# A four-layer graph network on one core: roots and sums moved between engines in three layers, a reordered setup, and a split sum beside the third layer's first pass

### Which function is being tuned?

```python
def _layernorm(x, axis=-1, eps=1e-05):
    m = jnp.mean(x, axis=axis, keepdims=True)
    v = jnp.var(x, axis=axis, keepdims=True)
    return (x - m) / jnp.sqrt(v + eps)

h = jnp.maximum(_layernorm(x), 0.0)
x = x + L0(h, src, dst, Wq, Wk, Wv, Wres)     # attention over edges, plus h @ Wres.T for all nodes
h = jnp.maximum(_layernorm(x), 0.0)
x = x + L1(h, edges, edge_attr_16, W, edge_w, b)   # (h @ W)[src] * (attr @ edge_w), summed by dst, + b
h = jnp.maximum(_layernorm(x), 0.0)
x = x + L2(...)
h = jnp.maximum(_layernorm(x), 0.0)
x = x + relu(gcn_conv(h, edges, W3, b3))      # degree**-0.5 on both ends, self loops

# L2, by node:
h = layer_norm(h, ln1_g, ln1_b)
ft = h @ W_attn                               # e = sum(ft[src]*ft[dst])/4, softmax by dst, weighted sum, elu
p = relu(h @ W_pool + b_pool)                 # segment maximum pm of p[src]
gate = sigmoid((h @ W_gself + pm @ W_gneigh + b_gate) @ W_gr + b_gr)
h2 = (elu(agg) * gate) @ W_hr + b_hr + h
h2 = layer_norm(h2, ln2_g, ln2_b)
out = elu(h2 @ W_si + b_si) + h2
```

### Which lines change?

In the setup the target indices are loaded first, the weights are loaded by ScalarE's queue, the split of the biases comes after the edge tables, and degree**-0.5 is computed on ScalarE and VectorE instead of GpSimd. In l0m the sum x0 + residual is made by an identity product of 512 columns in TensorE's accumulation, and ScalarE copies it out. In l1 the roots of the edge rows go to ScalarE and VectorE, the multiplication by ln1_g of l1n goes from VectorE to GpSimd, and x2 is added by two products of 512 columns instead of eight of 128. In l2n all roots go to ScalarE and VectorE; y comes back by eight transposes, and VectorE adds x2 in a step of its own. The gate's tanh moves from the pass to one call in s2. The second pass of layer 2 adds xe by one product of 512 columns. The phases touched get new orders `AT`; l0n, s0 and layer 3 are not changed.

```diff
@@ setup
-                g.tensor_tensor(tabs[:, 3, :], count[:, :], halfl[:, :], ALU.pow).then_inc(dinv_ready, 1)
+                act.activation(count_log[:, :], count[:, :], ACT.Ln).then_inc(guessed, 1)
+                act.activation(guess[:, :], count_log[:, :], ACT.Exp, scale=-0.5).then_inc(guessed, 1)
+                act.activation(guess2[:, :], guess[:, :], ACT.Square).then_inc(guessed, 1)
+                ch.link(v.scalar_tensor_tensor(out=guess2[:, :], in0=guess2[:, :], scalar=-0.5, in1=count[:, :],
+                                               op0=ALU.mult, op1=ALU.mult))
+                v.scalar_tensor_tensor(out=tabs[:, 3, :], in0=guess2[:, :], scalar=1.5, in1=guess[:, :], op0=ALU.add,
+                                       op1=ALU.mult).then_inc(dinv_ready, 1)
+                    for dst, src in loads:
+                        act.dma_start(dst, src).then_inc(loaded, 16)
@@ NodeNorms (l0m only: sum_on_pe=True)
+                if self.sum_on_pe:
+                    def copy_x2(i, h):
+                        act.wait_ge(self.mm_ready, i * U + h + 1)
+                        wait(act, self.x2_stored[h], 16 * i)
+                        wait(act, self.var_ready[1], (i - 1) * U + h + 1)
+                        act.activation(flat(self.x2[h]), bk(0, 2), ACT.Identity).then_inc(self.x2_ready, 1)
+                    if self.sum_on_pe:
+                        for b in range(2):
+                            ins = pe.matmul(bk(b), ident[:, :], flat(self.x0[h])[:, 512 * b:512 * b + 512], start=False,
+                                            stop=True)
@@ NodeOuts (l2n: roots_on_act=True, x2_on_dve=True)
+                    if self.x2_on_dve:
+                        for t in range(W):
+                            ins = pe.transpose(btile(self.by + t // 4, t % 4), self.hTh[h % 2][:, t, :], ident[:, :])
+                        ins.then_inc(self.y_ready, 1)
+                        return
                     pe.wait_ge(self.x_loaded[h], 16 * (i + 1))
-                    wait(pe, self.x3_ready, at - 1)
+                    for b in range(2):
+                        pe.matmul(bk(self.by + b), ident[:, :], flat(self.x2[h])[:, 512 * b:512 * b + 512], start=True,
+                                  stop=False)
                     for t in range(W):
-                        pe.matmul(btile(self.by + t // 4, t % 4), self.hTh[h % 2][:, t, :], ident[:, :], start=True,
-                                  stop=False)
-                        ins = pe.matmul(btile(self.by + t // 4, t % 4), ident[:, :], self.x2[h][:, t, :], start=False,
-                                        stop=True)
+                        ins = pe.matmul(btile(self.by + t // 4, t % 4), self.hTh[h % 2][:, t, :], ident[:, :],
+                                        start=False, stop=t % 4 == 3)
...
+                    if self.x2_on_dve:
+                        v.wait_ge(self.sum_link, at)
+                        v.wait_ge(self.x_loaded[h], 16 * (i + 1))
+                        v.tensor_tensor(flat(self.x3[h]), flat(self.x3[h]), flat(self.x2[h]), ALU.add
+                                        ).then_inc(self.x3_ready, 1)
+                if self.roots_on_act:
+                    for k, n in ((0, "O_REFINEH"), (1, "O_REFINE3")):
+                        steps[n] = lambda i, h, k=k: refine_root(
+                            v, self.newton_link[k], i * U + h + 1, self.small[k][h], self.guessed[k],
+                            self.rstd_ready[k])
@@ l1
-            outs = NodeOuts("l1n", phase, ctx, 0, groups, (0, 2, 4), False)
+            outs = NodeOuts("l1n", phase, ctx, 0, groups, (0, 2, 4), True)
-                    "ROOT": lambda i, h: inverse_root(g, root_link, i * U + h + 1, small[h], EW, var_ready, rstd_ready),
-                    "ROOT2": lambda i, h: inverse_root(g, root2_link, i * U + h + 1, small2[h], EW, var2_ready,
-                                                     rstd2_ready),
+                    "GUESS": lambda i, h: rough_root(act, root_link, i * U + h + 1, small[h], var_ready, guessed),
+                    "GUESS2": lambda i, h: rough_root(act, root2_link, i * U + h + 1, small2[h], var2_ready, guessed2)}
@@ l2, gate
-                    act.activation(g8[h][:, :], bk(7)[0:8, :], ACT.Tanh, scale=0.5, bias=hb8[:, :]
-                                   ).then_inc(tanh_ready, 1)
+                    act.activation(g8[h][:, :], bk(7)[0:8, :], ACT.Identity, scale=0.5, bias=hb8[:, :]
+                                   ).then_inc(logit_ready, 1)
@@ s2
+                    if gates:
+                        act.wait_ge(gate_loaded, 16)
+                        act.activation(gate[:, :], gate[:, :], ACT.Tanh).then_inc(gate_ready, 1)
@@ second pass of layer 2
+                    pe.matmul(bk(4 + h % 2), ident[:, :], flat(xe[h]), start=True, stop=False)
                     for w in range(EW):
-                        pe.matmul(btile(4 + h % 2, w), yT[h][:, w * C:(w + 1) * C], ident[:, :], start=True, stop=False)
-                        ins = pe.matmul(btile(4 + h % 2, w), ident[:, :], xe[h][:, w, :], start=False, stop=True)
+                        ins = pe.matmul(btile(4 + h % 2, w), yT[h][:, w * C:(w + 1) * C], ident[:, :], start=False,
+                                        stop=w == EW - 1)
```

More of the change, by code:

```diff
@@ L258, in bass_gnn, with source_loads, target_loads @@
             nload = len(loads)
[L260 to L265, removed]
+            def source_loads():
+                yield ints[0:FULL, 3, :], a["src"][0:FULL * L].rearrange("(p l) -> p l", l=L)
+                if REST:
+                    yield ints[FULL:FULL + 1, 3, 0:REST], a["src"][FULL * L:E].rearrange("(o l) -> o l", o=1)
+            def target_loads():
+                d = a["dst"]
+                yield ints[0:FULL, 0, :], d[0:FULL * L].rearrange("(p l) -> p l", l=L)
+                if REST:
+                    yield ints[FULL:FULL + 1, 0, 0:REST], d[FULL * L:E].rearrange("(o l) -> o l", o=1)
                 yield ints[0:1, 1, 1:L], d[0:L - 1].rearrange("(o l) -> o l", o=1)
@@ L285, in _ @@
                              ).then_inc(attr_in, 16)
[L286 to L295, removed]
                 sp.wait_ge(count_ready, 1)
-                sp.wait_ge(dinv_ready, 1)
                 for k in range(2):
                     sp.dma_start(masks[k].rearrange("(p l) -> p l", p=P), mask2[:, k, :]).then_inc(tabled, 16)
-                for k in range(5):
+                for k in (0, 1, 2, 4, 3):
+                    if k == 3:
+                        sp.wait_ge(dinv_ready, 1)
                     sp.dma_start(lin[k].rearrange("(p l) -> p l", p=P), tabs[:, k, :]).then_inc(tabled, 16)
@@ L309, in _ @@
                 sp.wait_ge(attr_in, 32)
-                sp.wait_ge(spread, 16 * 12)
                 sp.wait_ge(reloaded, 16 * 10)
                 sp.wait_ge(map_set, 16)
+            @block.scalar
+            def _(act):
+                with nc.allow_non_contiguous_dma(reason="a few columns of weights' length"):
+                    for dst, src in loads:
+                        act.dma_start(dst, src).then_inc(loaded, 16)
+                act.preload_act_table_set("natural_log_exp_and_others")
+                act.wait_ge(parts_ready, 1)
+                for k, dst in enumerate((bias3, biassi, biashr, bias1)):
+                    for j in range(3):
+                        act.dma_start(dst[j:j + 1, :], part[:, k, j, :]).then_inc(spread, 16)
+                act.wait_ge(count_ready, 1)
+                act.activation(count_log[:, :], count[:, :], ACT.Ln).then_inc(guessed, 1)
+                act.wait_ge(guessed, 1)
+                act.activation(guess[:, :], count_log[:, :], ACT.Exp, scale=-0.5).then_inc(guessed, 1)
+                act.wait_ge(guessed, 2)
+                act.activation(guess2[:, :], guess[:, :], ACT.Square).then_inc(guessed, 1)
+                act.wait_ge(spread, 16 * 12)
             @block.gpsimd
@@ L404, in _ @@
                               ).then_inc(gates_copied, 1)
[L405 to L414, removed]
                 ch.mark(v.scalar_tensor_tensor(out=tabs[:, 2, :], in0=more[:, :], scalar=BIG, in1=val[:, 0, :],
                                                op0=ALU.mult, op1=ALU.add))
-                ch.mark(v.tensor_copy(tabs[:, 0, :], val[:, 3, :]))
+                v.wait_ge(src_in, 16 * len(source_list))
+                ch.mark(v.tensor_copy(tabs[:, 0, :], ints[:, 3, :]))
                 ch.mark(v.tensor_copy(tabs[:, 1, :], val[:, 0, :]))
@@ L632, in bass_gnn, with __init__ @@
         class NodeNorms:
-            def __init__(self, name, phase, ctx, first, count, on_pool):
+            def __init__(self, name, phase, ctx, first, count, on_pool, sum_on_pe=False):
                 def sem(n):
@@ L817, in bass_gnn, with __init__ @@
         class NodeOuts:
-            def __init__(self, name, phase, ctx, first, count, banks, gain_on_pool, n2_depth=4):
```

(20 more changed lines are left out.)

135 lines of the change are left out of this document (87 added, 48 removed).

### What did one profiled run look like?

One profiled execution on the slowest core, in us unless ns is written; L12 is line 12 of the kernel. 1 busy time (PEld: TensorE's weight loads), 2 busy tenths in 40 slices (PEclk: granted clock), 3 DMA queues, 4 the chain that ended last, 5 costly groups with the idle time before them and its releaser, 6 DMA issues. The chain is left out here.

```text
span 4303.5 us, 64746 instructions
## 1 busy us (share of the span) xinstructions
PE 2995.2 (70%) x17243; PEld 2209.5 (51%) x17243; DVE 3077.6 (72%) x7282; ACT 2511.4 (58%) x5597; POOL 2805.7 (65%) x2808
## 2 busy tenths in 40 slices
PE   0777773365666588888888699999992778643333
PEld 0444441244555466666666466666661667533332
DVE  2899996788999688888888466666665777643333
ACT  0788984366666576676676476777761677510000
POOL 3777772577774466666666688888870333377777
PEclk9999997677777789889889899999995899855555
DMA  1677775688777455555555466666653778643332
GB/s 61 202 245 243 246 242 159 181 227 237 255 259 248 145 182 190 176 179 189 178 177 170 155 203 207 200 202 207 201 193 101 238 247 250 207 126 118 118 113 84
DMA packets 588190, 813.53 MB, mean 189 GB/s; under 512 B 94679, under 2 KB 375368, under 8 KB 588040
## 3 DMA queue, kind: packets, MB, share of 16 engines
q1 hardware_dynamic: 531624, 723.54, 51.7%
q0 software_dynamic: 56448, 88.63, 7.9%
HBM read 459.67 MB, written 355.45 MB: 189 GB/s over the span
## 5 line engine op out<-in xcount | busy, mean ns | idle before, releaser
L553 POOL DMA_INDIRECT l_xin<-t_n,l_index x588 | 661.4, 1125 | 197.3 <-issue 165.5
L553 POOL DMA_INDIRECT l_xin<-in_x_dram,l_index x392 | 449.9, 1148 | 141.6 <-issue 121.3
L553 POOL DMA_INDIRECT l_xin<-t_x,l_index x196 | 230.3, 1175 | 206.8 <-DVE l_index L546 144.0
L509 POOL TENSOR_TENSOR l2b_small<-l2b_small,half 128x4 f32<-128x4 f32 x98 | 116.5, 1189 | 337.6 <-DVE l2b_small L2071 337.6
L2173 ACT ACTIVATE l_hT<-ps 128x1024 f32<-128x1024 f32 x49 | 50.2, 1024 | 484.3 <-PE ps L2188 484.3
L1416 POOL DMA_INDIRECT row_map<-edge_row,scat_i x196 | 205.0, 1046 | 170.0 <-POOLq L81 106.7
L1421 POOL DMA_INDIRECT smap_i<-row_map,src_i x196 | 232.1, 1184 | 72.3 <-issue 65.6
L559 POOL DMA_INDIRECT out_dram<-l_res,l_index x196 | 205.2, 1047 | 65.3 <-issue 56.1
L2194 PE MATMUL ps<-w,l_total 128*128 128x128 f32 x392 | 101.7, 441 | 162.5 <-DVE l_total L2216 162.5
L2187 PE MATMUL ps<-ident,l_xin 128*128 128x128 f32 x196 | 84.6, 432 | 185.7 <-DMA l_xin<-t_n,l_index 185.7
L2212 DVE TENSOR_TENSOR_SCAN l_agg<-l_same,l_agg,l_hT 128x512 f32<-128x512 f32 x48 | 61.6, 1284 | 195.0 <-ACT l_hT L2173 195.0
(11 more groups left out here) (365 smaller groups left out, 10970.6 us busy)
## 6 DMA issues: line engine op xcount, KB each, us to landing
l0n_x<-in_x_dram SPq DMA_DIRECT2D x49, 512.0 KB, 4.9
hd_e<-l_hT SPq DMA_DIRECT2D x98, 256.0 KB, 2.1
t_x<-l0n_x SPq DMA_DIRECT2D x49, 512.0 KB, 5.5
t_n<-l0n_n SPq DMA_DIRECT2D x49, 512.0 KB
l0m_x<-in_x_dram SPq DMA_DIRECT2D x49, 512.0 KB, 7.5
t_x<-l0m_x SPq DMA_DIRECT2D x49, 512.0 KB, 6.9
t_n<-l0m_n SPq DMA_DIRECT2D x49, 512.0 KB
l1n_n<-t_n SPq DMA_DIRECT2D x49, 512.0 KB, 5.9
```

The costliest lines, as they stand in the source:

```text
L509: g.tensor_tensor(sm[:, RSTD, t], sm[:, VAR, t], half[:, t], ALU.pow).then_inc(link, 1)
L553: g.indirect_dma_start(out=dst[:, w, :], out_offset=None, in_=table, in_offset=bass.IndirectOffsetOnAxis(ap=index[:, w:w + 1], axis=0), bo ...
```

### How fast was the old version?

| what | value |
| --- | --- |
| median of 3 runs | 4304.88 us (4302.82 to 4316.41) |
| profiled execution | 4305.28 us, span 4303.5 us |
| mean granted clock of TensorE | 0.834 |
| phase l0b with l0m, 1000 to 1300 us | 24 blocks, 12.5 us each |
| phase l1 with l1n, 1600 to 2000 us | 21 blocks, 19.0 us each |
| phase l2 with l2n, 2600 to 3000 us | 24 blocks, 16.7 us each |

### What did the forecast say?

Bounds differed by phase: TensorE in l2n, VectorE and GpSimd's transfers in l0m, waits in l1. Savings of 85 (l2n), 30 (l0m), 60 (l1), 40 (setup) and perhaps 5 (second pass) summed to 220 us: 4085 us, range 4000 to 4180.

### Did it help?

New time over old: 0.9673, so faster.

The changed kernel takes 4163.7 us in the median (4162.31 to 4177.69, 4 runs) against 4305.26 us (4302.82 to 4316.41, 4 runs): a ratio of 0.9673, 95% interval 0.9656 to 0.969, 141.6 us less. The span of the profiled execution fell from 4303.5 to 4162.4 us.

The account below looks back on a forecast made before the run.

Parts of the forecast that it names:

- replacing eight products of 128 columns by two of 512: In l1: the wide products stream as many columns as before and give nothing.
- l2n: 85 us expected: In l2n: TensorE's load falls, GpSimd loses two powers; 1.75 us off each of 49 blocks, about 85 us.
- The engine loads: In l2n, per block: TensorE from 16.7 to about 14 us, VectorE to 13.3, ScalarE to 13.0.
- a pace of 14.9 us: In l2n: three engines near 13 to 14 us and a clock that may fall below 1.00 give 14.9 us a block.
- The rival, that the load of the engines ate the gain: In l2n, from a follow-up: turning rows a group later would save less than 15 us; no chance given.
- the columns are worth nothing: In l2n, from a follow-up: x2 products put back without the wait would leave it below 790 us; no chance given.
- Roots off GpSimd in l2n: In l2n: GpSimd gives back two powers of 1.67 us a block and their products.
- l1: 60 us expected: In l1: waits in the fixed order set 19 us; shorter roots and a new order give 1 to 2 us a block.
- l0m: 30 us expected: In l0m: VectorE loses 1.2 of 12 us a block, but GpSimd's 392 transfers, some 575 of 610 us, leave about 30.
- Setup: 40 us expected: In the setup: GpSimd's power of 31.74 us, which holds back the tables, goes and edges come earlier: 40 us.
- Second pass and s2: Layer 2's second pass gives perhaps 5 us; s2's tanh hides beside its loads.
- The bet on a slower kernel: New fixed orders of l1 and l2n lengthen turns by 2 us a block, ending near 4330 us; slower: chance 0.02.

### Why was the prediction right or wrong?

The prediction of 4085 us, 4000 to 4180, had the direction right and the size too large: 4163.7 us, 141.6 less instead of 220. The time lies within the range, near its slow end. Of the 78 us that are missing, l2n alone lacks 68 and l1 20; l0m gave 18 more than was said.

The phases are named as in the code: l0m is the node work beside the second pass of layer 0, l1 is layer 1 with its node work, and l2n is the node work beside the first pass of layer 2. A block is 1,024 nodes, and each phase has 49. A turn is one round of the fixed order in which every engine issues its steps, one block and one group of 512 edges.

**Main cause of the measured outcome.** Four phases became shorter: setup by 42, l0m by 48, l1 by 40 and l2n by 17 us. In l0m the sum on TensorE and the new order made the gain only together, and in l1 the largest lever is the new fixed order, not a saved instruction. With the new order and all work on the engines of before, l1 takes 840.3 us instead of 963.8, 123 us less. Both moves of work made with it cost time: with only ln1_g's multiplication moved to GpSimd l1 takes 881.8 us, with only the edge rows' roots moved to ScalarE and VectorE 883.0, with both 923.3 to 936.1. So the change kept 28 to 40 of 123 us. In the order before, replacing eight products of 128 columns by two of 512 alone left l1 at 966.5, as foreseen: the columns are the same.

**l2n: 85 us expected, 17 came.** This is the step that failed. The engine loads were summed about rightly: TensorE was said to fall from 16.7 us a block to about 14, VectorE and ScalarE to reach 13.3 and 13.0. The failing step was to turn them into a pace of 14.9 us, which leaves less than 1 us a block for waits between the engines and for the clock. The new order issues all eight gathers of a group of edges in the turn in which TensorE wants their rows, behind roots for which GpSimd itself waits. In the changed kernel TensorE waited 30.1 us in 400 for gathered rows, 1.25 us a block, and its granted clock was 0.93 on average, part of the time at 1.2 instead of 2.4 GHz. After nine of the 13 waits the next steps took 22.7 us longer in sum than in a turn without a wait, 0.95 us a block. Together that is 2.2 us, and 2.2 us lie between the 16.5 us that a block still takes and the 14.3 that it takes once the rows are turned one group later. With only that done l2n falls from 850.0 to 750.0 us and the kernel to 4063.17 us. TensorE is then busy 395 of 400 us at a clock of 1.00. For the 27.5 blocks of that stretch this is 14.4 us a block, with VectorE at 13.3 and ScalarE at 12.8: the loads of the prediction, at about its pace. The rival, that the load of the engines ate the gain, falls with it. So does "the columns are worth nothing": without the wait, putting the products for x2 back costs 101 us (851.3), 2.1 us a block where the prediction's sum had 2.66. In the order of the changed kernel it costs 7 us (857.0), and 24 further transposes a block cost nothing (849.8); TensorE is then busy without a gap and no longer waits for the rows, and yet the blocks come no faster or slower. The change itself took 0.27 us off each block, 16.75 to 16.5 us: that is 13 of the 17 us, and 4 lie at the ends of the phase.

The order before was not free of the same risk. Four of the eight gathers were issued in TensorE's turn there too, but they were the first of the eight that GpSimd issues in a row; they ended 5.5 us before TensorE wanted them, in the turn looked at, where the last of the changed kernel's ended 2.6 us before. With TensorE saturated by its own work they had the time to land.

The two losses belong together: behind nine of 13 waits of TensorE, the nine between 2.1 and 3.1 us long, some of what followed ran at the half clock; behind four, of 0.5 to 2.5 us, nothing did. The Trainium skill, "TensorE: Matmul & The Clock Gate", section on HAM oscillation, tells of a kernel whose array goes back to the half clock when it waits for a DMA in every tile of its loop. The trace agrees in direction: clock 0.93 with the waits, 1.00 once the array is kept busy, by added transposes as well as by real work. The split of the loss between the idle time and the clock is read from the timeline and was not tried by itself. Nor was the ring of waits (TensorE for the rows, VectorE for TensorE, GpSimd for VectorE, the gathers for GpSimd), which is read from the trace.

**Roots off GpSimd in l2n.** GpSimd's queue was said to be relieved by two powers of 1.67 us a block. This was right, and it is worth more than was said of it: with the powers put back on GpSimd alone l2n takes 904.3 us instead of 850.0, and 918.3 instead of 750.0 where the rows are turned a group later. GpSimd issues its gathers in order behind those powers; in the second of these kernels it was busy 325 of 400 us and issuing for 58 more, for 22 blocks.

**l1: 60 us expected, 40 came.** "Shorter roots and a new order may give 1 to 2 us a block": the order gave 2.5, and the roots took back 0.9. The busy shares were read as a small reserve (none above 79%, in a stretch that took in the end of the phase; 82% in its midst), but the waits of the old order were most of the reserve; once they were gone VectorE stood at 91 to 96%, so that small steps added there should count. The six small steps of the roots are such steps, 0.97 us a block in sum, which fits the 0.9; that they are the cause is argued and was not tried apart. The cost of GpSimd's 2.4 us multiplication was not in the sum at all. It saves VectorE a pass of 1.24 us, but one of VectorE's steps on 4 elements a partition takes 1.19 us in the mean, and in the turn looked at it ends when GpSimd's pass does (1710.49 against 1710.46 us); with the multiplication back on VectorE it takes 0.175 us. Other steps of VectorE got longer too, among them the scan (1.47 us for 1.33) and one of the roots' steps (0.45 for 0.16). Together the stretched steps add 1.65 us a block, 0.4 more than the pass saved: an estimate of 20 us for the phase. The rest of the 40 us, perhaps gathers held back in GpSimd's queue, stays open.
**l0m: 30 us expected, 48 came** (48 to 69 by the five kernels with the same code). The prediction took GpSimd's chain of 392 indirect transfers, some 575 us, as a floor, and put it under a phase of 610 us. The floor was about right: in the changed kernel the chain went from 739.6 to 1300.3 us, 561 us. But the phase was 644.3 us long, as its ends cost time beyond 12.5 us a block, so that some 70 us could come off instead of 30. In the changed kernel the phase ends 36 us after the chain, in the other four 12 to 14 us after it. VectorE's lost pass and the new order belong together: with the sum on TensorE in the old order 644.6 us, with the new order and the sum on VectorE 714.6, with both 576 to 596, with neither 644.3. With the new order and the old sum TensorE's largest wait was for the normalised rows from ScalarE (65.9 us in 200); what in the order brings that about was not found.

**Setup: 40 us expected, 42 came, for a reason half wrong.** The power of 31.74 us was seen as the larger part. With it put back and the new order of loads kept, the setup ends at 72.5 us: it is worth 15.4 us there, and the rest of the reordering, above all the loads split over two queues with the target indices first, 26.7 by subtraction.

**Second pass and s2.** Expected -5 and 0; measured +6.3, within the spread of 17 us for that pass, and +0.3 for s2, where the tanh hides as was said. The bet on a slower kernel, orders that lengthen the turns, did not come true as a whole, but its mechanism is what l2n shows.

### What carries over to other kernels?

When work is taken off a saturated engine, it asks sooner for what feeds it: check in the new order how long before it is asked for each feed is issued, and give it a whole turn if it can be had. Here one group of delay was worth 100 us, and without it 24 of 32 passes of 128 columns a block were worth 7. A new order and moved work should be timed apart, as in l1, where the order gave 123 us and the two moves took 83 to 96 back. A test that costs little is to add work to the engine in question: if the time stays, its load was not the limit, however full its row looks.

### What did the runs show of the hardware that was not expected?

A pass of GpSimd over 1,024 elements a partition (2.4 us) stretched a VectorE step on 4 elements a partition from 0.17 to 1.19 us in the mean, 1.41 us where it was looked at. And TensorE's busy share misleads when the granted clock moves: 369 of 400 us busy at 0.93 did the same blocks, with 24 transposes fewer in each, as 400 of 400 us at 1.00. Waits of TensorE of 2 to 3 us were enough to bring the half clock behind them, though not each time: nine times out of 12 in 400 us.
